# Putting sources and targets in order: four bf16 columns, from step 48 on, read out bank by bank

## What was changed

- `carried` holds four bf16 columns for each tile in place of two 32-bit ones: of source row and of target, the part that is a multiple of 128 and the rest below 128. They are made in iteration 2 of VectorE's loop by `carry`, with eight passes over 784 columns.
- `moves` is bf16. TensorE does the ordering products of super tile `s` in step `s + 48`, and VectorE makes `moves` for them two steps ahead of their use.
- 28 super tiles share one of the four PSUM banks; when 28 are done, `take` adds the two parts of each value and writes source row and target back, seven times in the stage.

```diff
--- before.py
+++ after.py
@@ -776,6 +776,11 @@
 HOTS = 4
 
 
+
+LATE = STEPS - SUPERS
+MOVED = 28
+
+
 def aggregate(nc, mem, name, table, at, degree=False, weigh=False, edge_rows=None, keys=None,
               order=False):
 
@@ -803,11 +808,14 @@
             key_loaded = [ph.sem(f"key_loaded{u}") for u in range(4)]
             ranked = ph.sem("ranked")
         if order:
-            carried = ph.sb("carried", [P, NT, 2])
-            moves = ph.sb("moves", [P, 2, GROUP * P])
+
+            carried = ph.sb("carried", [P, NT, 4], BF16)
+            part = [ph.sb(f"part{u}", [P, NT], I32) for u in range(2)]
+            moves = ph.sb("moves", [P, 2, GROUP * P], BF16)
+            whole_again = ph.sb("whole_again", [P, MOVED * GROUP, 2])
             moved_ps = [ph.psum(f"moved_ps{u}", [P, 512]) for u in range(4)]
-            ranks_ready, moves_ready, moved = (
-                ph.sem(n) for n in ("ranks_ready", "moves_ready", "moved"))
+            parted, carried_ready, moves_ready, moved, joined, taken = (
+                ph.sem(n) for n in ("parted", "carried_ready", "moves_ready", "moved", "joined", "taken"))
         block = ph.block()
 
         def relay(engine, arrivals):
@@ -901,12 +909,17 @@
                                     rows[:, bass.ds(first + k, 1), :].rearrange("p a c -> p (a c)"),
                                     start=(k == 0), stop=(k == GROUP - 1))
                 ins.then_inc(products, 1)
-                if order and j < SUPERS:
-                    pe.wait_ge(moves_ready, j + 1)
+                if order and j >= LATE:
+                    s = j - LATE
+                    pe.wait_ge(moves_ready, s + 1)
+                    if s == 0:
+                        pe.wait_ge(carried_ready, 4)
+                    if s % MOVED == 0 and s // MOVED >= 4:
+                        pe.wait_ge(taken, 2 * (s // MOVED - 3))
                     for k in range(GROUP):
-                        n = j * GROUP + k
-                        ins = pe.matmul(moved_ps[n // 256][:, cols(n % 256, 2)], moves[:, j % 2, cols(k, P)],
-                                        carried[:, n, :], start=True, stop=True)
+                        n = s * GROUP + k
+                        ins = pe.matmul(moved_ps[s // MOVED % 4][:, cols(n % (MOVED * GROUP), 4)],
+                                        moves[:, s % 2, cols(k, P)], carried[:, n, :], start=True, stop=True)
                     ins.then_inc(moved, 1)
 
         @block.vector
@@ -976,10 +989,32 @@
                     dve.wait_ge(moved, s - 1)
                 hot(moves[:, s % 2, :], at.rank[:, cols(s, GROUP)]).then_inc(moves_ready, 1)
 
-            if order:
-                dve.tensor_copy(carried[:, :, 0], at.row).then_inc(ranks_ready, 1)
-                dve.tensor_copy(carried[:, :, 1], at.dst).then_inc(ranks_ready, 1)
-                dve.wait_ge(ranks_ready, 2)
+            def carry():
+                for u, (value, get) in enumerate(((at.row, 0), (at.dst, 2))):
+                    if u == 1:
+                        dve.wait_ge(carried_ready, 2)
+                    dve.tensor_copy(part[0][:, :], value).then_inc(parted, 1)
+                    dve.wait_ge(parted, 3 * u + 1)
+                    dve.tensor_scalar(part[1][:, :], part[0][:, :], 8192 - P, None, ALU.bitwise_and).then_inc(parted, 1)
+                    dve.wait_ge(parted, 3 * u + 2)
+                    dve.tensor_copy(carried[:, :, get], part[1][:, :]).then_inc(carried_ready, 1)
+                    dve.tensor_scalar(part[0][:, :], part[0][:, :], P - 1, None, ALU.bitwise_and).then_inc(parted, 1)
+                    dve.wait_ge(parted, 3 * u + 3)
+                    dve.tensor_copy(carried[:, :, get + 1], part[0][:, :]).then_inc(carried_ready, 1)
+
+            def take(g):
+
+                n = MOVED * GROUP
+                parts = moved_ps[g % 4][:, 0:4 * n].rearrange("p (n c) -> p n c", c=4)
+                dve.wait_ge(moved, (g + 1) * MOVED)
+                if g > 0:
+                    dve.wait_ge(taken, 2 * g)
+                dve.tensor_reduce(whole_again[:, :, :], parts.rearrange("p n (v c) -> p n v c", c=2), AX.X, ALU.add
+                                  ).then_inc(joined, 1)
+                dve.wait_ge(joined, g + 1)
+                for x, out in enumerate((at.row, at.dst)):
+                    dve.tensor_copy(out[:, cols(g, n)], whole_again[:, :, x]).then_inc(taken, 1)
+
             if degree:
                 dve.memset(rows[:, :, D], 1.0).then_inc(filled, 1)
             if edge_rows is not None:
@@ -1001,15 +1036,14 @@
                     add(j)
                 if keys is not None and 0 <= j < SUPERS:
                     rank_of(j)
-                if order and 0 <= j < SUPERS:
-                    moves_of(j)
+                if order and j == 2:
+                    carry()
+                if order and j + 2 >= LATE and j + 2 - LATE < SUPERS:
+                    moves_of(j + 2 - LATE)
+                if order and j - 1 >= LATE and (j - LATE) % MOVED == 0:
+                    take((j - LATE) // MOVED - 1)
             if order:
-                dve.wait_ge(moved, SUPERS)
-                for u in range(4):
-                    n = min(256, NT - u * 256)
-                    pairs = moved_ps[u][:, 0:2 * n].rearrange("p (n c) -> p n c", c=2)
-                    dve.tensor_copy(at.row[:, cols(0, n, u * 256)], pairs[:, :, 0])
-                    dve.tensor_copy(at.dst[:, cols(0, n, u * 256)], pairs[:, :, 1])
+                take(SUPERS // MOVED - 1)
 
 
 BLOCKS = 7
```

## The program it belongs to

```python
def _L1_gnn_ref(node, edge_index, edge_attr, ...):
    src, dst = (edge_index[0], edge_index[1])
    msg = node[src] * edge_attr[:, None]
    deg = jnp.clip(jax.ops.segment_sum(jnp.ones_like(edge_attr), dst, num_segments=N), 1.0)
    agg = jax.ops.segment_sum(msg, dst, num_segments=N) / deg[:, None]
    ...

def _L3_gnn_ref(x, edge_index, ...):
    src = jnp.concatenate([edge_index[0], loop])
    dst = jnp.concatenate([edge_index[1], loop])
    ...
    m = jax.ops.segment_max(e, dst, num_segments=n)
    w = jnp.exp(e - m[dst])
    ...
```

## Baseline

| | |
|---|---|
| median of 3 runs | 11640.6 us (11637.05 to 11660.76) |
| the profiled execution | 11639.81 us, span 11637.3 us |
| `mean_sum`, first gather to last read of `moved_ps` | 5458.0 to 6954.7 us of the span |
| products by the one-hot matrices in it (line 900) | 1952 TensorE matmuls, 818.5 us busy |
| products that put in order (line 908) | 1568 TensorE matmuls, 5471.5 to 6799.7 us of the span |
| gathers (line 857) | 784 on GpSimd, 946 ns median each |
| building `moves` (line 926) | 196 on VectorE, 684 ns median each |

### Its profile

One profiled execution on the slowest core, in us unless ns is written; L12 is line 12 of the kernel. 1 busy time (PEld: TensorE's weight loads), 2 busy tenths in 40 slices (PEclk: granted clock), 3 DMA queues, 4 the chain that ended last, 5 costly groups with the idle time before them and its releaser, 6 DMA issues. The chain is left out here.

```text
span 11637.3 us, 144586 instructions
## 1 busy us (share of the span) xinstructions
PE 8580.0 (74%) x29642; PEld 6425.7 (55%) x29642; DVE 5154.4 (44%) x19209; ACT 2938.8 (25%) x8312; POOL 6277.7 (54%) x6501
## 2 busy tenths in 40 slices
PE   0840566785666876775777778768899996999996
PEld 0420344443444435664565553445788885888885
DVE  8264222202453113444222228753666665555555
ACT  0210000120000210002222124444566663444442
POOL 4777777777777777775544450110654440544431
PEclk8975778887778987896555579879665665555555
DMA  1310333444554444443222120001443331433332
GB/s 42 118 63 1 103 101 101 128 143 146 161 169 131 149 140 123 123 127 101 78 67 62 57 83 15 8 9 49 134 112 102 94 93 42 120 105 95 89 84 82
DMA packets 640705, 1090.10 MB, mean 94 GB/s; under 512 B 241840, under 2 KB 321744, under 8 KB 638992
## 3 DMA queue, kind: packets, MB, share of 16 engines
q0 software_dynamic: 275968, 646.67, 19.8%
q1 hardware_dynamic: 364048, 435.89, 11.7%
HBM read 863.36 MB, written 218.68 MB: 93 GB/s over the span
## 5 line engine op out<-in xcount | busy, mean ns | idle before, releaser
L900 PE MATMUL rel_sum_sums_ps<-rel_sum_rows,rel_sum_onehot 128*128 x5856 | 1810.0, 469 | 1407.5 <-ACTq L821 1216.2
L857 POOL DMA_INDIRECT rel_sum_rows<-rel_table,packed x2352 | 2351.3, 1000 | 754.1 <-issue 715.6
L900 PEld LDWEIGHTS rel_sum_sums_ps<-rel_sum_rows,rel_sum_onehot 128*128 128x128 f32 x5856 | 1324.2, 235 | 1803.1 <-issue 1579.6
L2016 PE MATMUL attend_sums_ps<-attend_weighed,attend_onehot 128*128 128x260 f32 (+1 forms) x3904 | 1723.5, 617 | 20.7 <-issue 13.3
L607 PE MATMUL rel_product_ps<-rel_w,rel_turned 128*128 128x512 f32 (+1 forms) x3000 | 1270.4, 581 | 303.5 <-DVE rel_out L629 152.2
L1940 POOL DMA_INDIRECT x_nodes<-rows,packed x784 | 744.9, 950 | 1104.4 <-SPq L1932 664.2
L2016 PEld LDWEIGHTS attend_sums_ps<-attend_weighed,attend_onehot 128*128 128x128 f32 x3904 | 1168.0, 313 | 271.4 <-issue 17.7
L1940 POOL DMA_INDIRECT x_nodes<-head_rows,packed x784 | 759.9, 969 | 827.4 <-SPq L1932 522.2
L857 POOL DMA_INDIRECT mean_sum_rows<-table,packed x784 | 771.5, 984 | 805.4 <-SPq L824 519.8
L607 PEld LDWEIGHTS rel_product_ps<-rel_w,rel_turned 128*128 128x128 f32 x3000 | 588.6, 201 | 947.7 <-issue 628.6
L942 DVE TENSOR_TENSOR acc<-acc,rel_sum_sums_ps 128x256 f32 (+1 forms) x732 | 308.0, 421 | 1683.6 <-PE rel_sum_sums_ps L900 1682.9
(11 more groups left out here) (328 smaller groups left out, 11251.6 us busy)
## 6 DMA issues: line engine op xcount, KB each, us to landing
rel_table<-rel_out SPq DMA_DIRECT2D x600, 256.0 KB, 3.4
x_nodes<-key_rows SPq DMA_DIRECT2D x392, 256.0 KB, 3.3
rel_sum_key_row<-key_rows SPq DMA_DIRECT2D x196, 256.0 KB
rel_sum_rows<-rel_table,packed POOLq DMA_INDIRECT x2352
rel_sum_erow<-edge_rows SPq DMA_DIRECT2D x196, 132.0 KB
rel_edge_rows<-in_attr SPq DMA_DIRECT2D x98, 256.0 KB
slots<-packed,dst_bucket POOLq DMA_INDIRECT x784, 2.1
edge_rows<-rel_edge_rows,src_bucket POOLq DMA_INDIRECT x784
```

Source lines behind the costliest of these rows:

```text
L857: pool.indirect_dma_start(rows[:, n % (DEEP * GROUP), 0:D], None, table, bass.IndirectOffsetOnAxis(at.packed[:, n, 0:1], 0)).then_inc(land ...
L900: ins = pe.matmul(sums_ps[j % 4][:, 0:width], onehot[:, j % HOTS, cols(k, P)], rows[:, bass.ds(first + k, 1), :].rearrange("p a c -> p (a ...
L2016: ins = pe.matmul(sums_ps[j % 4][:, 0:W], onehot[:, j % 4, cols(k, P)], weighed[:, j % 2, k, :, :].rearrange("p h c -> p (h c)"), start=(k ...
```

## Expected

TensorE's chain of products, wait and ordering bound the stage at 1497 us; with the change GpSimd's gathers, 1018 us and some 12 us of drain, make it about 1035 us, a gain of 460: kernel 11180 us, range 11120 to 11270 us.

## Timing with the edit

Run time went down by 4.0%.

The changed kernel takes 11180.94 us (median of 4 runs, 11157.19 to 11198.02) against 11639.01 us before: a ratio of 0.9601, with a 95% interval from 0.9579 to 0.9623. That is 458 us less, and the prediction was 11180 us. The profiled executions have spans of 11155.5 and 11637.3 us.

What follows compares the result with a forecast made beforehand.

Steps and rivals of the forecast that it cites:

- The limit before was TensorE's chain of sums, wait and ordering products: First 196 of the stage's 244 steps: 3.76 us of products, 1.23 us waiting, 1.87 us of ordering products bound it.
- The 6.86 us a step: Old kernel's first 196 steps: the claimed length of each, from 3.76, 1.23 and 1.87 us.
- GpSimd takes over: Changed stage: GpSimd becomes the limit, 784 gathers of 1.30 us taking 1018 us, and some 12 us of drain.
- two cases: TensorE in the changed stage: 2.8 us a step at clock 0.81, or 4.4 us at 0.53; it leaned to the first.
- the like stage without ordering: A similar stage with no ordering products, whose clock of 0.80 was the reason to expect the higher clock.
- its own sum at 0.53: Changed stage if the clock stays low: 64 x 5.2 + 174 x 4.4 = 1100 us, TensorE limiting from about super tile 64.
- That the change gains by removing the wait and by shortening the products: Ordering steps: moves ready two steps ahead remove the 1.23 us wait; bf16 shortens 1.87 us of products to a guessed 0.6.
- The price of a bf16 product: Ordering products: at most one 0.23 us record each, 4 x 0.23 = 0.93 us a step; the guess was 0.6 us.
- VectorE's passes and the readouts hide: Changed stage: VectorE's eight extra passes, some 7 us, and the seven readouts hide behind GpSimd.
- The way to a slower kernel: Wait survives and bf16 products cost as before: stage 1594 us, kernel 11738 us; chance of slower by over 0.2%: 0.02.

## Review

### Why the prediction was right

**The main cause.** The stage before ran 196 steps in one fixed pattern: sums, a pause of 1.23 us until VectorE had built the permutation matrix, 1.87 us of two-column 32-bit ordering products. In this pattern the granted TensorE clock was 0.53, almost all of it at the lower of its two levels (1.2 GHz), and a step took 6.7 us. The change breaks the pattern, the clock goes to 0.71 to 0.84, a step needs less time than GpSimd takes to gather its rows, and the stage falls to the time of its 784 gathers: 1013.8 us from the first to the last, against 1013.6 us in a kernel without any ordering. With three useless products a step put into the pause of the old kernel, and nothing else changed, the clock rose to 0.83 to 0.97 over the steps that order, the step fell to 4.11 us, and the kernel took 11235.5 us against 11634.3. So a higher clock alone, with the wait and all the products still there, gives 399 us where the change gives 458.

**The limit before was TensorE's chain of sums, wait and ordering products.** Right. GpSimd's 519.8 us of waiting for the ring fell to 4.9 us. The 6.86 us a step that were added up from the parts are a little too much: the records overlap, and the steps lie 6.72 us apart.

**GpSimd takes over, at 1.30 us a gather, in all 1018 us and 12 us of drain.** Right: 1013.8 us for 783 intervals is 1.295 us each, and the last read starts 11 us after the last gather.

**The clock.** The prediction gave two cases, 2.8 us a step at 0.8 and 4.4 us at 0.53, and leaned to the first because the like stage without ordering had 0.80. The forecast was right and the reason thin: it knew no cause for the 0.53, so that the clock rose was in part luck. Little hung on it, as its own sum at 0.53 was only some 70 us longer and still inside the range. No run shows that case: in every kernel that left out the wait or the 32-bit products or both, the clock was 0.71 or more in each of the stage's windows of 100 or 120 us. The same eight matmuls of sums take 3.76 us at the lower level and 1.99 us at the upper. The busy share does not tell the level here: TensorE was busy 76.3 us of 100 at a clock of 0.53 in the old kernel, and 77.2 us at 0.88 in the same window with the moves built ahead. The Trainium skill says in "TensorE: Matmul & The Clock Gate", section "What's actually happening", that the default state is throttled and that activity releases it. The two levels agree with this trace; how busy TensorE was does not by itself tell which of them was granted, as the two windows show.

**That the change gains by removing the wait and by shortening the products.** This treated the two as parts of a sum, with the clock as something apart. That was wrong, though it left the forecast right: neither is needed beside the other. With the moves built ahead and the 32-bit products kept, the kernel took 11171.4 us; with bf16 products and the wait kept, 11183.1 us; with both, 11180.9 us. The terms do not add, since each edit changes the clock of all other matmuls and the floor then cuts off the rest. Added up at a clock that stays at 0.53, the stage would take about 1250 and 1230 us in the first two; their 784 gathers started within 1022.9 and 1046.9 us, so both came to about the gathers' floor.

**The price of a bf16 product.** Mis-sized: the guess was 0.5 to 0.6 us for the four of a step, the trace has 0.24 us (0.25 to 0.29 in other steps). It had no weight, as TensorE now waits 394.4 us for rows. The weight load went from a median of 333 ns for each of two records to 98 ns for one. A 32-bit load at the high clock took 190 ns, so a bf16 load is about half of one even there. The Trainium skill, same page, section "Weight-path perf modes", has a fast weight load for 128 weights that are not FP32. The trace is in line with that, though no run here separates the fast load from other effects of bf16.

**VectorE's passes and the readouts hide.** Right in sum, since the gathers take as long as without them.

**The way to a slower kernel.** It said: the wait survives and the products cost what they did, with 48 steps at the pace of the gathers ahead of them, 11738 us. The change is not that kernel, but a near one was run: with the ordering 48 steps later and read out by bank, and the 32-bit products and the wait kept, the kernel took 11701.2 us, 0.5% more than before, with the clock at 0.53. The delay with its readout by bank costs time by itself; it is there because the readout by bank overwrites source rows that the gathers must have read.

**What stays open.** Which property of the pattern the clock answers to is not settled. The pause alone does not do it (with bf16 products it is still 1.23 us a step, 240.8 us in all, and the clock is 0.72 to 0.89), and neither do the two-column products alone (with the moves ahead, 0.77 to 0.88). Both together do, whether the clock stood at 0.50 when the pattern began (the old kernel) or at 0.82 over the 100 us before (the ordering delayed by 48 steps). How far the clock would rise with other lengths of the pause or other products was not tried.

### What to carry to other kernels

Where a stage holds one granted clock near 0.5 while TensorE is three quarters busy, price the step at both clocks before adding up the parts: a small edit to its rhythm (matrices built two steps ahead, here two lines) may give back more than the wait it removes. Then look for the next engine's floor, for that is what any one of several edits will reach; here the simplest sufficed, and the others bought nothing more.

### What the runs showed of the hardware that was not expected

- More work can be less time: 588 useless products (1,176 records) in TensorE's pause made the kernel 3.3% faster, by the clock.
- A working clock can be lost by starting a busier pattern: from 0.82 at 54.4 us busy of 100 to 0.53 at 77.6 us.
- A gather can grow longer beside VectorE's work. In the changed kernel no gather without a VectorE instruction beside it (349 of them) took more than 0.96 us; the other 435 took 1.03 us in the mean. During the eight passes over 784 columns they took up to 1.76 us:

```profile
5476.14 1.06 DVE L1000 CAST mean_sum_carried<-mean_sum_part 128x784 bf16<-128x784 int32 x1
5476.64 1.20 POOL L865 DMA_INDIRECT mean_sum_rows<-table,packed  x1 [0.30 <-issue]
...
5479.47 0.57 DVE L998 TENSOR_SCALAR mean_sum_part<-mean_sum_part 128x784 int32<-128x784 int32 x1
5479.86 1.76 POOL L865 DMA_INDIRECT mean_sum_rows<-table,packed  x1 [0.30 <-issue]
```

  Not all of VectorE's work does this. With the moves built ahead, 18 gathers that lay beside only a one-hot compare (for over 0.4 us) took 1.32 us in the mean, and 9 beside only a compare for the moves took 0.95 us. The Trainium skill, "GPSIMD Engine Reference", section "Key points", says that GpSimd shares its SBUF interfaces with VectorE, with contention where a VectorE instruction has two SBUF inputs or runs in a 2-port mode. The trace agrees in part: both kinds of compare have two SBUF inputs, and only the one-hot ones show it. Whether the passes over 784 columns, with one input, run in a 2-port mode no row shows. It matters once gathers are the floor. With bf16 products in steps 0 to 195, the 464 gathers beside VectorE's work took 1.09 us in the mean and all of them 1032 ns, against 990 in the changed kernel, and their first and last starts lay 1046.9 us apart against 1013.8.
